# Four early score tiles, clips ahead of the last joins, and the output's normalisation moved to ScalarE one stage later

### Which function is being tuned?

```python
q, k, v = (x @ W.T + b for W, b in ((Wq, bq), (Wk, bk), (Wv, bv)))   # 4 heads of 32
scores = clip(q @ k.T / sqrt(32), -10, 10); scores = where(adj == 0, -10, scores)
out = softmax(scores) @ v @ Wo.T + bo + x
x1 = layernorm(x + layernorm(out) * gamma + beta)
Wh = x1 @ W
e = leaky_relu(Wh @ a[:128] + (Wh @ a[128:]).T, 0.2); e = where(adj > 0, e, -inf)
x2 = layernorm(x1 + elu(softmax(e) @ Wh))
```

### Which lines change?

EARLY goes from two to four. For batches after the first, score tile 1 goes to ps_rest, and the tiles after it alternate between ps[1] and ps[0]. The joins of blocks 6 and 7 come after the fourth clip instead of after the first and the fourth. The statistics of the output are taken at clips 12 and 14, with one variance for all eight tiles at clip 18, where before there were two halves, the first of them ahead of the next attention. The normalisation is now an activation of ScalarE, with a scale and a shift for each row, in the next batch's `layers`, around the copies of xT; the stores follow it. The last batch ends as before.

```diff
-    EARLY = 2
+    EARLY = 4
...
+        def ps_scores(i, g):
+
+            return (ps[0], ps_rest)[g] if i and g < 2 else ps[(g + int(i > 0)) % 2]
...
-        TAIL_ACT = {0: ("elu", 6), 1: ("rstd", 0), 2: ("elu", 7), 11: ("rstd", 1)}
-        TAIL_DVE = {0: ("join", 6), 1: ("out", 0), 3: ("join", 7), 7: ("stats", 1), 8: ("variance", 1),
-                    12: ("out", 1)}
+        TAIL_ACT = {1: ("elu", 6), 3: ("elu", 7), 26: ("out_rstd", 0)}
+        TAIL_DVE = {3: ("join", 6), 4: ("join", 7), 12: ("stats", 0), 14: ("stats", 1),
+                    18: ("variance_all", 0), 30: ("shift", 0)}
...
             for i in range(B):
                 if i < B - 1:
                     stack(i + 1)
-                store(i, 0)
+                if i:
+                    store(i - 1, 0)
+                    store(i - 1, 1)
                 if i < B - 2:
                     load_x(i + 2)
-                store(i, 1)
+            store(B - 1, 0)
+            store(B - 1, 1)
...
+            def out_tiles(i, which):
+
+                act.wait_ge(out_shift_ready, i + 1)
+                act.wait_ge(out_stored, i * 32 + 16)
+                for t in which:
+                    b = slice(t * P, (t + 1) * P)
+                    ins = act.activation(out_sb[:, b], h1[:, b], ACT.Identity, bias=out_shift[:, t:t + 1],
+                                         scale=out_rstd[:, t:t + 1])
+                    if t % (NT // 2) == NT // 2 - 1:
+                        ins.then_inc(out_ready, 1)
...
                 if not last:
-                    save_xT(i + 1)
-                rstd_of(i * 4 + 1)
+                    save_xT(i + 1, 0)
+                if i:
+                    out_tiles(i - 1, range(0, 3))
+                if not last:
+                    save_xT(i + 1, 1)
+                if i:
+                    out_tiles(i - 1, range(3, NT))
+                rstd_of(i * 3 + 1)
...
                 elif g == 1:
+                    pe.wait_ge(max_ready, i * NT)
+                elif g == 2:
                     pe.wait_ge(pT_act, i * NT)
                     pe.wait_ge(pT_dve, i * NT)
+                elif g == 3:
+                    pe.wait_ge(exp_ready, i * NT * HEADS + 1)
...
                     if t == NT - 1 and not last:
                         scores(i + 1, 0, 0)
+                        scores(i + 1, 0, 1)
                     times_wh(t - 1)
                 if not last:
-                    scores(i + 1, 0, 1)
+                    scores(i + 1, 0, 2)
+                    scores(i + 1, 0, 3)
                 times_wh(NT - 1)
...
+                    elif step == "shift":
+                        dve.wait_ge(rstd_ready, i * 3 + 3)
+                        dve.scalar_tensor_tensor(out=out_shift[:], in0=mean[:], scalar=-1.0, in1=out_rstd[:],
+                                                 op0=ALU.mult, op1=ALU.mult).then_inc(out_shift_ready, 1)
...
-                end("stats", 0)
-                end("variance", 0)
+                if last:
+                    end("stats", 0)
+                    end("variance", 0)
```

More of the change, by code:

```diff
@@ L117, in build @@
         neg_max = sb("neg_max", [P, NT])
+        out_rstd = sb("out_rstd", [P, NT])
+        out_shift = sb("out_shift", [P, NT])
         den = sb("den", [P, NT])
@@ L241, in build @@
         h_read = sem("h_read")
+        out_shift_ready = sem("out_shift_ready")
         out_ready = sem("out_ready")
@@ L374, in rstd_of, with save_xT @@
                 act.activation(dst[:, w], ln_var[:, w], ACT.Exp, scale=-0.5).then_inc(rstd_ready, 1)
[L377 to L381, removed]
+            def save_xT(i, half):
+                s = slice(half * HALF, (half + 1) * HALF)
+                act.wait_ge(xT_ps, i * 2 + half + 1)
+                act.activation(xT[:, s], ps[0][:, s], ACT.Copy).then_inc(xT_ready, 1)
+            def out_tiles(i, which):
[7 more added lines that the diff above has]
+                        ins.then_inc(out_ready, 1)
             def high_part(i, n):
@@ L406, in exponential @@
                     act.wait_ge(h_ps, i * NT - int(g == E_SLOTS))
-                act.activation(slot(g), ps[g % 2][:], ACT.Exp, scale=SCALE
+                act.activation(slot(g), ps_scores(i, g)[:], ACT.Exp, scale=SCALE
                                ).then_inc(exp_ready, 1)
@@ L421, in inverse @@
                                    ).then_inc(r_ready, 1)
-                for g in range(0 if i else EARLY, NT * HEADS):
+                for g in range(0 if i else 2, NT * HEADS):
                     exponential(i, g, tail)
@@ L442, in layers @@
                 if not last:
-                    save_xT(i + 1)
-                rstd_of(i * 4 + 1)
+                    save_xT(i + 1, 0)
[6 more added lines that the diff above has]
+                rstd_of(i * 3 + 1)
                 act.wait_ge(shift_ready, i + 1)
-                act.wait_ge(rstd_ready, i * 4 + 1)
+                act.wait_ge(rstd_ready, i * 3 + 1)
                 for t in range(NT // 2, NT):
@@ L460, in layers @@
                     save_v(i + 1, ps_rest)
-                rstd_of(i * 4 + 2, dst=rstd_x[:, :, 0])
+                rstd_of(i * 3 + 2, dst=rstd_x[:, :, 0])
                 if not last:
@@ L499, in second_end @@
                                    ).then_inc(elu_ready, 1)
+                elif step == "out_rstd":
+                    rstd_of(i * 3 + 3, dst=out_rstd)
                 elif step == "rstd":
-                    rstd_of(i * 4 + 3 + n, slice(n * NT // 2, (n + 1) * NT // 2))
-            save_xT(0)
+                    rstd_of(i * 3 + 3 + n, slice(n * NT // 2, (n + 1) * NT // 2))
+            save_xT(0, 0)
+            save_xT(0, 1)
             act.wait_ge(wT_ps, 2)
@@ L535, in _ @@
             layers(B - 1, True)
-            for step in TAIL_ACT.values():
+            for step in (("elu", 6), ("rstd", 0), ("elu", 7), ("rstd", 1)):
                 second_end(B - 1, *step)
@@ L588, in scores @@
                     s = slice(half * HALF, (half + 1) * HALF)
-                    mm = pe.matmul(ps[g % 2][:, s], k_st[:, h, j * P:(j + 1) * P], q_st[:, h, s],
+                    mm = pe.matmul(ps_scores(i, g)[:, s], k_st[:, h, j * P:(j + 1) * P], q_st[:, h, s],
                                    start=True, stop=True)
@@ L646, in sums @@
                     mm.then_inc(sums_ready, 1)
-                for g in range(EARLY, NT * HEADS + HEADS + LAG, 2):
+                for g in range(EARLY if i else 2, NT * HEADS + HEADS + LAG, 2):
                     if g < NT * HEADS and i == 0:
@@ L915, in layers @@
                     if t == 3:
-                        dve.wait_ge(rstd_ready, i * 4 + 1)
+                        dve.wait_ge(rstd_ready, i * 3 + 1)
                         dve.scalar_tensor_tensor(out=shift[:], in0=mean[:, NT // 2:NT], scalar=-1.0,
@@ L941, in layers @@
                 dve.wait_ge(sd_ps, i + 1)
-                dve.wait_ge(rstd_ready, i * 4 + 2)
+                dve.wait_ge(rstd_ready, i * 3 + 2)
                 dve.tensor_tensor(sd_col[:], ps[1][:, 0:2 * NT].rearrange("p (t c) -> p t c", c=2),
@@ L974, in end @@
                         dve.wait_ge(elu_ready, i * NT + n + 1)
+                        dve.wait_ge(out_ready, i * 2)
                         chain(dve.tensor_scalar(h1[:, b], h_exp[:, b], 1.0, -1.0, ALU.min, ALU.add))
@@ L988, in end @@
                         variance(half_tiles)
+                    elif step == "variance_all":
+                        need(joined["stats"])
+                        variance()
+                    elif step == "shift":
+                        dve.wait_ge(rstd_ready, i * 3 + 3)
+                        dve.scalar_tensor_tensor(out=out_shift[:], in0=mean[:], scalar=-1.0, in1=out_rstd[:],
+                                                 op0=ALU.mult, op1=ALU.mult).then_inc(out_shift_ready, 1)
                     elif step == "out":
-                        dve.wait_ge(rstd_ready, i * 4 + 3 + n)
+                        dve.wait_ge(rstd_ready, i * 3 + 3 + n)
                         dve.wait_ge(out_stored, i * 32 + 16)
@@ L1052, in _ @@
             end = layers(B - 1, True)
-            for step in TAIL_DVE.values():
+            for step in (("join", 6), ("join", 7), ("out", 0), ("stats", 1), ("variance", 1), ("out", 1)):
                 end(*step)
```

### What did one profiled run look like?

One profiled execution on the slowest core, in us unless ns is written; L12 is line 12 of the kernel. 1 busy time (PEld: TensorE's weight loads), 2 busy tenths in 40 slices (PEclk: granted clock), 3 DMA queues, 4 the chain that ended last, 5 costly groups with the idle time before them and its releaser, 6 DMA issues.

```text
span 802.8 us, 13841 instructions
## 1 busy us (share of the span) xinstructions
PE 724.9 (90%) x5077; PEld 420.9 (52%) x5085; DVE 722.0 (90%) x1499; ACT 649.0 (81%) x892; POOL 64.1 (8%) x84
## 2 busy tenths in 40 slices
PE   6699999998989998999899999899899998899795
PEld 4222684347833477336763378433683347733485
DVE  2799989999899988998989988999889999899786
ACT  5798698978889788896988969887788978889484
POOL 0101010100101001010000101010010100101000
PEclk9899999999999999999999999999999999999788
DMA  7434474336624295243752446434662428615100
GB/s 260 111 76 80 99 168 88 73 73 151 142 69 93 55 199 130 55 86 82 166 131 53 92 106 158 93 70 76 148 149 59 92 54 184 143 25 96 27 1 26
DMA packets 40978, 81.11 MB, mean 101 GB/s; under 512 B 6096, under 2 KB 23504, under 8 KB 40912
## 3 DMA queue, kind: packets, MB, share of 16 engines
q0 software_dynamic: 10368, 37.75, 23.0%
q1 hardware_dynamic: 29680, 42.29, 22.0%
q10 hardware_dynamic: 864, 0.20, 0.2%
HBM read 8.92 MB, written 4.19 MB: 16 GB/s over the span
## 4 chain that ended last, share of the span: by engine, by line
PE 37%; DVE 31%; ACT 17%; issue 8%; DMA 5%; SPq 0%; DVEq 0%; ACTq 0%; POOLq 0%
DVE p_sb L838 8%; DVE e_sb L838 6%; PE ps_u L738 5%; PE ps_rest L644 5%; ACT p_sb L474 5%; PE ps_u L629 5%; PE ps L726 5%; ACT p_sb L468 4%; DMA acc<-u_sb 4%; PE ps L589 4%; DVE u_sb L819 3%; ACT p_sb L407 2%; PE ps L602 2%; DVE u_sb L902 2%; DVE p_sb L956 2%
## 5 line engine op out<-in xcount | busy, mean ns | idle before, releaser
L407 ACT ACTIVATE p_sb<-ps 128x1024 f32<-128x1024 f32 x184 | 179.0, 1027 | 14.5 <-PE ps L589 7.8
L838 DVE SCALAR_TENSOR_TENSOR p_sb<-p_sb,clip_t 128x1024 f32<-128x1024 f32 x161 | 188.7, 1222 | 0.0
L589 PE MATMUL ps<-q_st,k_st 128*128 128x512 f32 x448 | 142.2, 429 | 12.0 <-ACT p_sb L407 7.5
L629 PE MATMUL ps_u<-p_sb,v_sb 128*32 128x512 f32 x736 | 119.8, 598 | 10.6 <-DVE acc L819 6.0
L589 PEld LDWEIGHTS ps<-q_st,k_st 128*128 128x128 f32 x448 | 73.8, 190 | 105.2 <-ACT p_sb L407 65.1
L738 PE MATMUL ps_u<-u_sb,p_sb 128*128 128x128 f32 x1024 | 124.9, 276 | 0.0
L644 PE MATMUL ps_rest<-p_sb,ones 128*32 128x512 f32 x736 | 122.6, 603 | 0.0
L738 PEld LDWEIGHTS ps_u<-u_sb,p_sb 128*128 128x128 f32 x1024 | 120.3, 192 | 1.3
L468 ACT ACTIVATE p_sb<-p_sb,sd_col 128x1024 f32<-128x1024 f32 x64 | 73.2, 1144 | 24.0 <-DVE row_max L956 24.0
L726 PE MATMUL ps<-ident,p_sb 128*128 128x128 f32 x512 | 70.0, 280 | 20.9 <-ACT p_sb L474 20.5
L416 ACT ACTIVATE u_sb<-ps_rest 128x1024 f32<-128x1024 f32 (+1 forms) x72 | 66.7, 926 | 25.6 <-PE ps_rest L644 25.6
(11 more groups left out here) (119 smaller groups left out, 908.6 us busy)
## 6 DMA issues: line engine op xcount, KB each, us to landing
acc<-u_sb POOLq DMA_DIRECT2D x40, 512.0 KB, 4.5
q_st<-u_sb SPq DMA_DIRECT2D x112, 128.0 KB, 2.3
k_st<-u_sb SPq DMA_DIRECT2D x112, 128.0 KB, 2.4
xb_sb<-rows POOLq DMA_DIRECT2D x16, 512.0 KB, 5.0
xb_sb<-x_sb POOLq DMA_DIRECT2D x16, 512.0 KB, 6.0
x_sb<-in_x SPq DMA_DIRECT2D x8, 512.0 KB, 4.2
out_dram<-u_sb SPq DMA_DIRECT2D x16, 256.0 KB, 2.3
u_sb<-in_adj SPq DMA_DIRECT2D x4, 512.0 KB, 8.6
```

Of the source, the lines that this page charges most:

```text
L407: act.activation(slot(g), ps[g % 2][:], ACT.Exp, scale=SCALE).then_inc(exp_ready, 1)
L589: mm = pe.matmul(ps[g % 2][:, s], k_st[:, h, j * P:(j + 1) * P], q_st[:, h, s], start=True, stop=True)
L629: mm = pe.matmul(ps_u[d, s], v_sb[:, j, d], probs(j, h, half), start=True, stop=True)
L838: dve.scalar_tensor_tensor(out=slot(g), in0=slot(g), scalar=LO, in1=clip_t[:, j, :], op0=ALU.max, op1=ALU.min).then_inc(probs_ready, 1)
```

### How fast was the old version?

| | us |
|---|---|
| median of three runs | 805.67 |
| the profiled execution: its time | 804.69 |
| its span | 802.8 |
| TensorE busy | 724.9 (90%) |
| VectorE busy | 722.0 (90%) |
| ScalarE busy | 649.0 (81%) |
| GpSimd busy | 64.1 (8%) |

### Faster or slower?

The kernel now needs 2.5% less time.

The changed kernel takes 785.94 us (median of four runs, 785.07 to 788.19) against 805.21 us for the kernel before in the same rounds. The ratio is 0.9754, with a 95% interval of 0.9721 to 0.9787: 19.3 us less, or 2.75 us for each of the seven boundaries.

The account below looks back on a forecast made before the run. VectorE was taken to set the pace behind each boundary, with TensorE limiting the gain to 2.3 of 3.2 us. Seven boundaries at 2.3 us give 16 us, so 805.7 - 16 = 789.7 us; predicted 790 us, range 784 to 798 us.

Parts of the forecast that it names:

- VectorE bounds the stretch behind a boundary: In the 15 us after a batch boundary VectorE sets the pace: busy 14.96 us, against TensorE 13.82 and ScalarE 12.72 us.
- ScalarE's tiles would be nearly free: Around the copies of xT, ScalarE's eight normalising tiles fill waits of 1.28 and 2.00 us and cost 0.1 to 0.3 us.
- The relief of VectorE: Per boundary VectorE loses 2.7 us of normalising and about 0.63 us of variance, gains a 0.16 us shift: net 3.2 us less.
- TensorE would let only part of the relief through: Behind a boundary TensorE has 1.2 us idle, perhaps 3 us with the earlier start, so 2.3 of 3.2 us comes through.
- sums that start one to three microseconds sooner: At the next attention's start, clips ahead of the joins let TensorE's first column sums start one to three microseconds sooner.
- only move later: The output's first statistics move to where VectorE has as much to do, so they pay nothing.
- The feared other side: Early tiles delay the last block, ScalarE's tiles the new xT; each boundary loses 1 us: 813 us; chance of slower 0.04.

### Why was the prediction right, and which of its terms were off?

The time fell from 805.21 to 785.94 us, where 790 us was predicted with a range of 784 to 798 us. The main cause: VectorE set the pace of the attention, the change takes 2.5 us of work from it at each of seven boundaries, and the early score tiles keep it from idling in the time that this frees. Where TensorE's clock stayed at full, a batch went from 94.8 to 92.3 us. Neither part does it alone. With the order of work alone (four early tiles, clips ahead of the joins, all output work still on VectorE) the kernel took 808.03 us; with the output part alone (one variance, ScalarE normalises) 796.13 us; with both 785.94 us.

That VectorE bounds the stretch behind a boundary was right. With the order alone, TensorE's first column sums come 0.4 us sooner after the first exponential (9.01 against 9.39 us on average), and 1.1 us are given back in the attention behind. There TensorE can't multiply the next block with v before VectorE has scaled the product of the last one, and its larger wait of that kind grew from 6.0 to 12.3 us in all. With the whole change, but the eight normalising instructions on VectorE, the time was 807.47 us: 1.92 us more VectorE work made a batch at full clock 1.9 us longer. That work stood right ahead of the last two clips, so this run alone wouldn't show that VectorE bounds the attention before them. But three kernels with VectorE's full load, in three orders, took 805 to 808 us. The Trainium skill says in "Perfetto Trace Analysis", section "Identifying the Most-Contended Engine", that for VectorE the share of busy time tells how near it is to its limit, and that for TensorE the matmuls' busy time does not. This case agrees for VectorE in the 15 us behind a boundary, which it was busy for 14.96 us. It agrees for TensorE, as one score tile on its own is listed at 0.73 us and two made back to back at 1.17 us together.

That ScalarE's tiles would be nearly free was right. They take 3.27 us and fill two waits of 1.28 and 2.00 us, and the logarithm behind them still starts 0.20 us after the variance it needs, as it did before.

The relief of VectorE was sized too large: 3.2 us per boundary predicted, 2.49 us measured. The prediction took eight instructions at their duration of 343 ns, 2.7 us. But one starts before the one ahead of it ends. In the kernel before four of them started at 333.94 us and the clip behind them at 334.97 us, so eight cost 2.06 us, or 257 ns each (timeline, kernel before):

```profile
333.94 1.12 DVE L902 TENSOR_SCALAR u_sb<-u_sb,mean,rstd_col 128x128 f32<-128x128 f32 x4
334.97 1.23 DVE L838 SCALAR_TENSOR_TENSOR e_sb<-e_sb,clip_t 128x1024 f32<-128x1024 f32 x1
```

With 0.63 us for the variance and 0.16 us for the shift that makes 2.5 us, which is what was measured. The Trainium skill, "VectorE: DVE Perf Modes", section "The DRAIN you can't avoid", has it that a next instruction that isn't held starts earlier; the trace agrees for these four.

The step that failed outright is that TensorE would let only part of the relief through, 2.3 of 3.2 us. All of the 2.5 us that VectorE was really relieved of came through. TensorE's room was read from its idle time, 1.2 us in 15 us, but its busy time has room in it too: the two score tiles at 0.73 us apiece against 1.17 us together. The two come from the changed kernel (timeline):

```profile
308.45 1.17 PE L622 MATMUL ps<-q_st,k_st 128*128 128x512 f32 x4
312.98 0.73 PE L622 MATMUL ps<-q_st,k_st 128*128 128x512 f32 x2 [0.66 <-ACT p_sb L427]
```

And TensorE's waits until VectorE had scaled a product, 10.5 us in all before (6.0 and 4.5 us), shrank to 1.3 us, though a new wait of 0.56 us for the last clip came into each attention, 3.9 us in all. TensorE limits in part what more there is to gain: with eight further VectorE instructions left out (the output's statistics, 1.39 us per batch) the kernel took 782.22 us, and a batch at full clock was only 0.4 to 0.8 us shorter.

The two misses, a relief of 3.2 us for 2.5 us and a share of 2.3 of 3.2 us for all of it, worked against each other: that 2.3 us came so near to 2.5 us was luck. Seven times 2.5 us give 788 us. The rest of the way to 786 us goes with the clock, which the prediction left out: in the profiled executions TensorE's granted clock was at half in six stretches of six batches before and in three after, and the part of a batch up to the next attention took 35.62 us on average before and 35.23 us after, though it takes the same 34.93 to 34.99 us in both where the clock stays at full. That is 0.39 us of the 2.85 us by which a batch became shorter. It is hardly an accident of the two executions: the mean granted clock was 0.979 on average in four executions of the changed kernel (0.977 to 0.981), 0.974 in nineteen of the kernel before (0.969 to 0.979), and 0.983 to 0.986 in all ten with the order alone. Why the kernels differ in it, the runs don't show.

The effect of the order was seen but taken for the wrong thing. The prediction expected sums that start one to three microseconds sooner because the clips stand ahead of the joins. They do start 1.3 us sooner after the first exponential (8.05 against 9.39 us), but because of the early tiles. With the joins put back after the first and the fourth clip and the rest of the change kept, the kernel took 786.83 us and the sums came as soon (8.05 us); with the tiles put back and the joins kept, it took 798.04 us (9.28 us). Without the early tiles TensorE makes the third score tile behind the last block of the graph attention, and VectorE, now with less of its own to do, waits a microsecond for it. In the kernel before the same gap was hidden, as VectorE came later to its third clip: the first statistics and their variance stood ahead of its first clip, 1.53 us, and the normalisation of the first half ahead of its third, 1.03 us. It idled 0.23 us from the first exponential to the sums, against 1.27 us with the output part alone. So the prediction's step that the first statistics "only move later" and pay nothing leans on the early tiles: by these traces their move helps to open the gap where the tiles come late. No run moves them alone.

The feared other side, a loss of 1 us per boundary because the last block and the new xT come later, did not come: at one boundary the four clips ran with a single gap of 0.32 us while TensorE made that block, and the second copy of xT starts 2.40 us ahead of the next variance in both kernels.

What stays open: why the kernel with the order alone was a little slower than the one before (808.03 against 805.08 us, an interval that just reaches no difference), with VectorE's work unchanged. VectorE idled 0.59 us instead of 0.23 us ahead of its first column sums; that is part of it. Nor is it tested by itself that the stores come a stage later, or that the first statistics and their variance no longer stand ahead of the next attention. That VectorE's 2.49 us of work and the 2.4 to 2.5 us of time at full clock agree leaves little room for either, but doesn't separate them. And the 21.5 us by which the kernel in which VectorE normalises is slower than the changed one is more than seven times 1.9 us. Its mean granted clock was lower in every one of ten executions (0.961 to 0.972 against 0.977 to 0.981), and half-clock stretches in the column sums made two of its six attentions 1.7 and 1.5 us longer; another 1.8 us lie ahead of the first batch's cut, in all kernels whose traces were taken in those rounds.

### What carries over to other kernels?

When one engine sets the pace, the work that it does ahead of a late input hides how late the input is: if the work is taken away or moved, put ready input in its place (here two more score tiles made early), or part of the relief turns into idle time (here 1.0 of 2.3 us). Size such a relief by the distance between starts in a busy stretch, not by the durations listed. And when two traces are compared, compare repeats at the same granted clock: here the clock was worth 0.39 of 2.85 us, and it differed from kernel to kernel.

### What did the runs show of the hardware?

Four VectorE instructions on 128x128 f32 of 343 ns each took up 1.03 us from the first one's start to that of the clip behind them, 257 ns each. The same eight tiles on ScalarE, from SBUF with a scale and a shift for each row, are listed at 482 ns, and five in a row took 2.02 us, so 385 ns from start to start.

TensorE's granted clock fell to half for single stretches, in places that differed from batch to batch: in `layers` (the part of a batch between two attentions), in the attention, or, in two of six batches, around the end of a wait of 2.5 us for VectorE's last clip. A stretch in `layers` made that part 0.2 to 1.4 us longer. The kernel with the order alone had none in six batches and the kernel before had six, at nearly equal times. How much clock a kernel is granted is its own and repeats: the mean over an execution was 0.983 to 0.986 in ten executions with the order alone, 0.969 to 0.979 in nineteen of the kernel before, and 0.961 to 0.972 in ten of the kernel in which VectorE normalises late. The Trainium skill, "TensorE: Matmul & The Clock Gate", section "Part 1: The HAM clock gate", says that the clock follows how busy TensorE has been of late. The two stretches around the end of a wait of 2.5 us agree with it, though four such waits had none; the stretches in `layers` don't show it plainly, as TensorE was busy for 3.84 of the 4 us from 374 us on in the kernel before, and the fall came at 378.2 us.
